# Five places in a step for the chains beside an attention pipeline, each chain with places of its own

**Trace summary.** The page is one execution under the profiler, slowest core; times in us unless marked ns, Lnnn a source line. Parts: engine busy times, 40 slices in busy tenths (PEclk is TensorE's granted clock), DMA queues, the critical chain, the costliest instruction groups (busy, mean ns, idle before and its releaser), DMA issues.

```text
span 500.5 us, 9555 instructions; the slowest of 8 cores (490.7 to 500.5 us)
## 1 busy us (share of the span) xinstructions
PE 442.3 (88%) x2898; PEld 291.9 (58%) x2898; DVE 327.9 (66%) x713; ACT 292.5 (58%) x698; POOL 135.1 (27%) x252
## 2 busy tenths in 40 slices
PE   8999896998869999899999999999998854769993
PEld 5999785885434445445454454454554421768992
DVE  3698766977668687686777776886893322334451
ACT  4345231123538767778877698777678751435661
POOL 2003040215216112334103243122121051053453
PEclk9999997999999999999999999999999985589997
DMA  8953303312001333001334002359000026133110
GB/s 228 311 193 122 108 1 70 73 37 61 0 1 37 68 73 130 2 2 38 73 68 129 1 2 56 74 154 238 2 1 1 1 61 154 34 72 98 37 32 25
DMA packets 22995, 35.92 MB, mean 72 GB/s; under 512 B 6107, under 2 KB 17276, under 8 KB 22882
## 3 DMA queue, kind: packets, MB, share of 16 engines
q1 hardware_dynamic: 21538, 32.23, 25.0%
q0 software_dynamic: 1408, 3.09, 2.2%
HBM read 23.36 MB, written 6.30 MB: 59 GB/s over the span
## 4 chain that ended last, share of the span: by engine, by line
PE 36%; ACT 6%; issue 6%; DVE 5%; DMA 2%; another core or an unknown queue 1%; POOL 1%; ACTq 0%; DVEq 0%; POOLq 0%
PE ring L696 20%; PE O L696 8%; PE CV L696 7%; ACT P L1081 4%; DMA out<-y_rows,tile_rows 2%; DVE rm L1332 2%; DVE tok_rows L1374 1%; DVE sums L1346 1%; PE CV L877 1%; ACT P L1113 0%; ACT qk L1050 0%; ACT sq L1036 0%; ACT sums L1093 0%; DVE y_rows L1479 0%
## 5 line engine op out<-in xcount | busy, mean ns | idle before, releaser
L1332 DVE TENSOR_REDUCE rm<-ring 120x1 f32<-120x360 f32 x384 | 183.5, 526 | 50.4 <-PE ring L696 46.4
L1081 ACT ACTIVATE P<-ring 120x360 f32<-120x360 f32 x384 | 152.3, 474 | 45.8 <-PE ring L696 45.0
L696 PE MATMUL ring<-big 128*120 128x360 bf16 (+1 forms) x384 | 101.0, 330 | 10.0 <-DMA big<-parts 4.4
L696 PE MATMUL ring<-stack_second 96*120 96x360 bf16 (+1 forms) x384 | 97.8, 329 | 3.8 <-ACT P L1081 2.2
L696 PEld LDWEIGHTS ring<-big 128*120 128x120 bf16 (+1 forms) x384 | 48.7, 133 | 50.6 <-issue 25.4
L696 PEld LDWEIGHTS ring<-stack_second 96*120 96x120 bf16 (+1 forms) x384 | 47.7, 132 | 50.3 <-issue 32.1
L1631 POOL CAST rmp<-rm 120x6 bf16<-120x6 f32 x96 | 22.5, 235 | 137.7 <-DVE rm L1341 111.6
L1113 ACT ACTIVATE P<-ring,b 128x120 f32<-128x120 f32 x104 | 29.1, 367 | 23.1 <-PE ring L696 19.5
L696 PE MATMUL O<-P,v_second 120*32 120x360 f32 x384 | 39.0, 478 | 2.9 <-ACT P L1081 2.9
L1731 POOL DMA_INDIRECT out<-y_rows,tile_rows x26 | 25.8, 993 | 50.6 <-DVE y_rows L1482 38.4
L696 PE MATMUL O<-P,v_first 120*32 120x360 f32 x384 | 39.0, 478 | 0.2 <-ACT P L1081 0.2
(11 more groups left out here) (158 smaller groups left out, 587.9 us busy)
## 6 DMA issues: line engine op xcount, KB each, us to landing
raw<-x SPq DMA_DIRECT2D x12, 570.0 KB, 5.2
big<-parts SPq DMA_DIRECT2D x96, 45.0 KB, 2.1
stack_second<-parts SPq DMA_DIRECT2D x96, 45.0 KB, 2.1
w<-c_w SPq DMA_DIRECT2D x16, 256.0 KB, 3.7
big<-w_conv SPq DMA_DIRECT2D x6, 448.0 KB, 10.5
tile_rows<-sorted_rows SPq DMA_DIRECT2D x5, 483.8 KB, 7.2
sorted_rows<-c_empty SPq DMA_DIRECT2D x1, 1935.0 KB, 12.2
sorted_rows<-c_empty SPq DMA_DIRECT2D x1, 1209.4 KB, 16.5
```

The lines of the kernel that those rows point to most:

```text
L696: return nc.tensor.matmul(out_ap, lhsT, rhs, start=start, stop=stop, skip_group_check=True, **kw)
L1081: nc.scalar.activation(P[n % NP][:, j % 2, :], half(use)[0:KB, :], ACT.Exp, scale=SCALE).then_inc(read[slot(use)], 1)
L1332: nc.vector.tensor_reduce(rm[u % 2][:, n // 2, n % 2:n % 2 + 1], half(use)[0:KB, :], AX.X, ALU.max).then_inc(read[slot(use)], 1)
```

**Starting point.**

- time, median of three: 504.26 us
- profiled execution, span of its slowest core: 500.5 us
- TensorE busy: 442.3 us (88%)
- VectorE busy: 327.9 us (66%)
- ScalarE busy: 292.5 us (58%)
- GpSimd busy: 135.1 us (27%)
- row maxima (VectorE, x384): 183.5 us, 526 ns each
- exponentials (ScalarE, x384): 152.3 us, 474 ns each

**Computes.**

```python
h = conv7x7_stride3(x, W) + b                     # 16 x 720 tokens x 128
h = h + attn(layernorm(h))                        # 8 heads of 16, rotary q and k, softmax, out projection
n = layernorm(h)                                  # inside the last layer, on n:
o = softmax(q @ k.T / 4) @ v @ Wo + bo
t = layernorm2(n + o)
e, w = argmax(softmax(t @ gate)), max(softmax(t @ gate))
out = h + w * (gelu(t @ W1[e] + b1[e]) @ W2[e] + b2[e])
```

**Patch.** The one list of two places per step becomes five: after each of the four score products (0 to 3) and at the step's end (4). Each of the five chains gets its own table on every engine. The maxima of all units go through one table of counts per step (`MAX_AHEAD` before the first score product, `MAX_MORE` after it), the rows that go into the stack and the four operations on the softmax sums (evacuate, spread, invert, scale) have a step and a place each. In the convolution the first maximum product moves from tap 105 to tap 108, its 36 maxima go over 43 taps instead of 44, the value projections move some taps, and lists name the order of VectorE and ScalarE. No operation is added or left out.

```diff
-FIRST_AT = {..., "v.0": 21, "v.1": 23}
+FIRST_AT = {..., 'v.0': 24, 'v.1': 25}
-MAX0_AT, MAX0_TAPS, MAX0_FIRST = IMAGE_TAPS + 28, 44, 36
-ROWS_AFTER = 12
+MAX0_AT, MAX0_TAPS, MAX0_FIRST = 108, 43, 36
+ROWS_AFTER = 15
-AHEAD = (0, 0, 2, 4, 0, 3, 0, 0)
-ROW_LAG = 2
-MAX_STEPS = ((OWN_STEPS, 10),) + ((1, 10), (0, 10)) * 4
+GLOBAL_STEPS = UNITS * STEPS
+MAX_AHEAD = ((4, 1), (11, 2), (12, 1), (13, 1), (22, 1), (24, 2), (28, 1), (33, 1), (36, 4), (38, 1), (39, 2), (44, 1), (57, 1),
+ (60, 3), (62, 1), (65, 1), (79, 1), (80, 1))
+MAX_MORE = ((6, 5, 4, 5, 5, 5, 6, 5, 4, 5, 3, 1), (1, 5, 5, 5, 4, 4, 5, 5, 5, 5, 4, 0), (5, 4, 5, 6, 4, 2, 5, 4, 4, 4, 1, 0),
...
+ROWS_AT = ((None, None, None, (4, 4)), ((6, 4), (8, 4), (11, 4), (13, 4)), ((17, 4), (19, 4), (22, 4), (25, 0)),
...
+def maxima_table():
+    order = [(0, n) for n in range(MAX0_FIRST, MAXIMA)] + [(u, n) for u in range(1, UNITS) for n in range(MAXIMA)]
+    ahead, table, at = dict(MAX_AHEAD), [], 0
+    for g in range(GLOBAL_STEPS):
+        early, late = ahead.get(g, 0), MAX_MORE[g // STEPS][g % STEPS]
+        table.append((order[at:at + early], order[at + early:at + early + late]))
+        at += early + late
...
 PE_AT (one chain of each, the others alike)
-    {"out.0": (-5, 1), "mean.0": (-2, 1), "var.0": (-1, 1), "q.0": (1, 0), "k.0": (2, 0), "out.1": (2, 1),
-     "mean.1": (3, 0), "var.1": (3, 1), "v.0": (6, 1), "q.1": (5, 0), "k.1": (5, 1), "v.1": (7, 0)},
+    (0, 1): {"out.0": (-5, 4), "var.0": (-1, 4), "mean.0": (-2, 4), "q.0": (1, 1), "k.0": (2, 3), "out.1": (2, 4),
+             "var.1": (3, 4), "mean.1": (3, 1), "v.0": (6, 4), "q.1": (5, 1), "k.1": (5, 4), "v.1": (7, 2)},
+    (1, 1): {"out.0": (-5, 3), "mean.0": (-2, 4), "var.0": (-1, 4), "q.0": (1, 1), "k.0": (2, 1), "out.1": (3, 0),
+             "mean.1": (3, 1), "var.1": (4, 1), "v.0": (6, 4), "v.1": (7, 2), "q.1": (5, 0), "k.1": (6, 1)},
...
+PLACES = 5
+SUMS_AT = (((6, 3), (7, 1), (8, 1), (8, 4)), ((12, 2), (13, 1), (13, 1), (13, 4)), ((18, 3), (19, 1), (20, 3), (21, 4)),
...
 tensor engine
                     for j in range(GH):
                         scores(u, s, j)
                         for of, n in more[j:j + 1]:
                             maxima(of, n)
-                        if j == 1:
-                            chain_steps(u, s, 0)
+                        chain_steps(u, s, j)
...
-                    chain_steps(u, s, 1)
+                    chain_steps(u, s, 4)
 scalar engine
-                    exps(u, s, 0)
-                    exps(u, s, 1)
-                    if u and s == 1:
-                        invert_sums(u - 1, 1)
-                    if s == NB + 2:
-                        invert_sums(u, 0)
-                    chain_steps(u, s, 0)
-                    exps(u, s, 2)
-                    exps(u, s, 3)
...
+                    for j in range(GH):
+                        exps(u, s, j)
+                        for of, g in sums_in("evac", u, s, j):
+                            evac_out(of, g)
+                        for of, g in sums_in("invert", u, s, j):
+                            invert_sums(of, g)
+                        chain_steps(u, s, j)
 vector engine (convolution; each number is the maximum behind which it stands)
-                if n == 6:
-                    low_rows(14)
-                    combine(16)
-                elif n == 12:
-                    low_rows(15)
-                    combine(17)
-                elif n == 18:
-                    low_rows(16)
-                elif n == 24:
-                    low_rows(17)
-                elif n == 29:
-                    fold(1)
+                in_convolution(DVE_BETWEEN.get(n, ()))
+DVE_BETWEEN = {2: ('rows.14',),
+ 6: ('combine.16',),
+ 10: ('rows.15',),
+ 12: ('combine.17',),
+ 17: ('rows.16',),
+ 24: ('rows.17',),
+ 29: ('fold.1',)}
 vector engine (attention)
-                    for of, n in more[:2]:
-                        reduce_rows(of, n)
...
-                    chain_steps(u, s, 0)
-                    for of, n in more[2:]:
-                        reduce_rows(of, n)
-                    chain_steps(u, s, 1)
+                    for place in range(PLACES):
+                        for of, n in more[place:place + 1] if place < GH else more[GH:]:
+                            reduce_rows(of, n)
+                        for of, g in sums_in("spread", u, s, place):
+                            spread_sums(of, g)
...
+                        chain_steps(u, s, place)
 gpsimd engine (places 0 and 4 only)
+                    chain_steps(u, s, (0,))
...
                     for of, j in heads_of(*next_max(u, s)):
                         row_max_parts(of, j)
-                    chain_steps(u, s)
...
+                    chain_steps(u, s, (4,))
```

More of the change, by code:

```diff
@@ L172 @@
 PIECES = ("q", "qp", "k", "kp", "v")
-FIRST_AT = {"mean.0": 3, "mean.1": 3, "var.0": 7, "var.1": 9, "q.0": 12, "qp.0": 12, "k.0": 13, "kp.0": 14,
-            "q.1": 16, "qp.1": 17, "k.1": 18, "kp.1": 19, "v.0": 21, "v.1": 23}
+FIRST_AT = {'mean.0': 3,
+ 'mean.1': 3,
+ 'var.0': 7,
+ 'var.1': 9,
+ 'q.0': 12,
+ 'qp.0': 12,
+ 'k.0': 13,
+ 'kp.0': 14,
+ 'q.1': 16,
+ 'qp.1': 17,
+ 'k.1': 18,
+ 'kp.1': 19,
+ 'v.0': 24,
+ 'v.1': 25}
+DVE_EARLY = ('weights.0', 'rows.0', 'weights.1', 'rows.1', 'combine.2', 'weights.2', 'add', 'rows.2', 'combine.3', 'weights.3',
[5 rows of a table added]
+DVE_BETWEEN = {2: ('rows.14',),
[5 more added lines that the diff above has]
+ 29: ('fold.1',)}
+DVE_LATE = ('even.1', 'odd.1')
+ACT_EARLY = ('rows.9', 'shared.0', 'rows.10', 'rows.11', 'inverse.0', 'inverse.1', 'rows.12', 'high.0', 'middle.0', 'high.1',
+ 'middle.1', 'rows.13', 'rows.14', 'rows.15', 'rows.16', 'rows.17', 'shared.1', 'head.0', 'head.1', 'head.2')
 CONSTS_AT = IMAGE_TAPS + 2
-MAX0_AT, MAX0_TAPS, MAX0_FIRST = IMAGE_TAPS + 28, 44, 36
-ROWS_AFTER = 12
+MAX0_AT, MAX0_TAPS, MAX0_FIRST = 108, 43, 36
+ROWS_AFTER = 15
 EARLY_RING = 4
@@ L190, in first_max @@
     return range(lo * MAX0_FIRST // MAX0_TAPS, hi * MAX0_FIRST // MAX0_TAPS)
-AHEAD = (0, 0, 2, 4, 0, 3, 0, 0)
-ROW_LAG = 2
-MAX_STEPS = ((OWN_STEPS, 10),) + ((1, 10), (0, 10)) * 4
+GLOBAL_STEPS = UNITS * STEPS
+MAX_AHEAD = ((4, 1), (11, 2), (12, 1), (13, 1), (22, 1), (24, 2), (28, 1), (33, 1), (36, 4), (38, 1), (39, 2), (44, 1), (57, 1),
+ (60, 3), (62, 1), (65, 1), (79, 1), (80, 1))
+MAX_MORE = ((6, 5, 4, 5, 5, 5, 6, 5, 4, 5, 3, 1), (1, 5, 5, 5, 4, 4, 5, 5, 5, 5, 4, 0), (5, 4, 5, 6, 4, 2, 5, 4, 4, 4, 1, 0),
+ (0, 4, 3, 3, 4, 5, 4, 3, 4, 5, 5, 0), (4, 5, 6, 5, 6, 4, 3, 5, 5, 4, 0, 0), (0, 4, 4, 4, 5, 3, 5, 5, 5, 4, 4, 0),
+ (4, 5, 5, 5, 5, 5, 4, 4, 4, 4, 1, 0), (0, 0, 0, 0, 0, 0, 0, 0, 0, 0, 0, 0))
+ROWS_AT = ((None, None, None, (4, 4)), ((6, 4), (8, 4), (11, 4), (13, 4)), ((17, 4), (19, 4), (22, 4), (25, 0)),
+ ((28, 4), (30, 4), (33, 4), (35, 4)), ((40, 4), (46, 4), (46, 4), (49, 0)), ((53, 4), (54, 4), (56, 4), (59, 4)),
+ ((64, 0), (66, 4), (69, 4), (72, 0)), ((76, 4), (78, 4), (81, 4), (83, 4)))
 def heads_table():
@@ L214, in first_heads, with heads_in @@
     return FIRST_HEADS.get(t, [])
-def next_max(u, s):
[L219 to L227, removed]
+def maxima_table():
[5 more added lines that the diff above has]
+        at += early + late
+    assert at == len(order)
+    return table
+MAXIMA_TABLE = maxima_table()
+def next_max(u, s):
+    return MAXIMA_TABLE[u * STEPS + s]
 def heads_of(*maxima):
     return [(u, n // HEAD_MAXIMA) for some in maxima for u, n in some if n % HEAD_MAXIMA == HEAD_MAXIMA - 1]
[L235 to L239, removed]
+def heads_in(u, s, place):
+    return [(of, j) for of, at in enumerate(ROWS_AT) for j in range(GH) if at[j] == (u * STEPS + s, place)]
 def first_chain(t):
@@ L250, in first_chain @@
             yield step, int(hf)
[L253 to L258, removed]
+CHAINS = ((1, 0), (0, 1), (1, 1), (0, 2), (1, 2))
 def unit_stacked(u):
@@ L267, in chain_no @@
     return l * B + i
-PE_AT = (
[12 rows of a table removed]
-)
-DVE_AT = (
[8 rows of a table removed]
-)
-ACT_AT = (
[11 rows of a table removed]
[L306 to L314, removed]
+PE_AT = {
[15 rows of a table added]
+}
+DVE_AT = {
[12 rows of a table added]
+}
+ACT_AT = {
[13 rows of a table added]
+}
+POOL_AT = {
+    (1, 0): {"normalise.0": (0, 4), "normalise.1": (3, 4), "rest.0": (5, 4), "rest.1": (5, 4), "low.0": (6, 4),
+             "low.1": (6, 4)},
+    (0, 1): {"normalise.0": (-2, 4), "rest.0": (3, 4), "normalise.1": (2, 4), "low.0": (4, 4), "rest.1": (6, 4),
+             "low.1": (7, 0)},
+    (1, 1): {"normalise.0": (-1, 0), "rest.0": (2, 4), "normalise.1": (3, 0), "low.0": (3, 4), "rest.1": (5, 4),
+             "low.1": (7, 0)},
+    (0, 2): {"normalise.0": (1, 4), "normalise.1": (4, 4)},
+    (1, 2): {"number.0": (-13, 4), "normalise.0": (-11, 4), "scatter.0": (-3, 0), "scatter.1": (2, 4)},
+}
+PLACES = 5
+SUMS_AT = (((6, 3), (7, 1), (8, 1), (8, 4)), ((12, 2), (13, 1), (13, 1), (13, 4)), ((18, 3), (19, 1), (20, 3), (21, 4)),
[5 rows of a table added]
 DVE_SCALES = UNITS - 1
```

(208 more changed lines are left out.)

**After the run.** The kernel now needs 1.4% less time.

The changed kernel takes 496.7 us (median of four runs) beside 503.45 us for the kernel before; the ratio is 0.9855, with a 95% interval from 0.9806 to 0.9904, so it is 1.45% faster. The profiled execution's slowest core has a span of 496.3 us.

What follows compares the result with a forecast made beforehand. It took TensorE to bound the kernel nearly everywhere; 504.3 us less 3 in the convolution and 3.5 in the attention gave about 497.8 us, with 490 to 505.5 us as the range.

Steps and rivals of the forecast that it cites:

- The bound: Nearly everywhere in the kernel: TensorE bounds it, so reordering can save only TensorE's idle time and what a low clock costs.
- The convolution, predicted at 3 us: First maximum product moved from tap 105 to 108: shorter stop and perhaps no low clock, together 3 us saved.
- a stop cut from 4.39 to about 2.8 us: Convolution, TensorE waiting for the DMA that stacks the first image: nine products ahead instead of six shorten it.
- the low clock behind it: Convolution, 79.75 to 86 us: it cost about 3 us of work; half, 1.5 us, counted as saved.
- The attention, predicted at 3.5 us: Eight attention stretches hold some 14 us of idle TensorE; a quarter, 3.5 us, was expected back.
- The way to be slower: Attention: chain steps placed before inputs are ready double TensorE's idle time, adding 12 us, 513 us; slower by over 0.5%: 0.17.
- The tail, predicted at nothing: Behind the attention: the order stays in the main as before, so no saving was counted.

**Why the time came out as predicted, and where the steps to it missed.**

**The main cause.** The kernel became 1.45% faster (ratio 0.9855; medians 503.45 and 496.7 us) by two parts of the change that add up, and not by the five places for the chains, which give it its name. The new order in the convolution alone (first maximum product three taps later, value projections and rows later, VectorE's splits spread among the maxima) gives 0.9901 (0.9838 to 0.9964), and the last exponential of the attention comes 4.2 us earlier. The new counts of maxima per step and the steps of their rows alone give 0.9952 (0.9907 to 0.9996) and 5.0 us there. With both, the new places of the softmax sums, and every chain step back at its place of before, the ratio is 0.9867 (0.9808 to 0.9926) and the last exponential 8.4 us earlier; the intervals do not tell this from the 0.9855 of the whole change, whose last exponential is 7.0 us earlier.

**Luck in the sum.** The prediction of 497.8 us counted on 3 us in the convolution and 3.5 in the attention, 6.5 in all; 496.7 us was measured, with the last exponential 7.0 us earlier. But the convolution gave more than its term (4.8 us behind the first row maximum) and the attention less (2.2 us), so the sum fits because two misses of opposite sign nearly cancel.

**The bound.** The prediction took TensorE's order of work as the bound, and idle time of TensorE and its low clock as all there is to save. The runs fit this up to the last unit: the counts stayed, row maxima and exponentials kept their durations within 1 ns, and the gain lies where waits of TensorE became shorter or its clock fell less.

**The convolution, predicted at 3 us (1.5 for a stop cut from 4.39 to about 2.8 us, 1.5 for the low clock behind it).** The stop became 2.90 us, and the granted clock from 76 to 90 us rose from a mean of 0.77 over the cores to 0.91. What a low clock costs is read from the changed kernel's own cores, which run the same program. Busy time from 76 to 90 us of cores 1, 0 and 3; the clock is the third number from the end:

```profile
76.00:90.00 14.00, 11.13 (x67) 10.40 (x67) 12.25 (x17) 2.81 (x3) 0.97 (x1) 1.00 0.34 71
...
76.00:90.00 14.00, 11.11 (x58) 10.31 (x57) 11.68 (x17) 2.31 (x2) 0.00 (x0) 0.88 0.37 72
...
76.00:90.00 14.00, 11.14 (x50) 10.38 (x50) 9.48 (x12) 2.31 (x2) 1.56 (x1) 0.76 0.32 67
```

At clocks of 1.00, 0.88 and 0.76 the stretch from the first row maximum to the last tap takes 29.0, 30.2 and 31.4 us on these cores. So 0.12 of clock cost 1.2 us, and the rise from 0.77 to 0.91 is worth about 1.4 us, near the predicted 1.5. The Trainium skill's page "TensorE: Matmul & The Clock Gate", section "HAM oscillation — how this bites in real kernels", describes this pattern, a wait for a DMA that leaves the work behind it at half rate, and counts half of the throttled time as lost. The trace agrees with the pattern; by its count 0.12 of 14 us would be an estimate of 1.7 us, and the cores show 1.2. VectorE is busy 12.25 us of the 14 at full clock and 9.48 at the lowest, so a faster TensorE likely meets it sooner and loses a part again; no run shows this.

The term missed a part. That stretch shrank by 4.8 us, not 3. (The stacking DMA ends the stop in both kernels and the first row maximum comes at much the same time, 69.6 us behind the first product beside 70.1, so three taps done ahead of it are three fewer behind it.) Its parts are read from cores with the same mean clock. At 0.76 it takes 34.8 us in the kernel before, 32.9 with only the first maximum product three taps later, and 31.3 with the whole convolution part; at 0.88 it takes 33.9, 31.9 and 30.3. So three taps taken out of the stretch gave 1.9 to 2.0 us and not 1.5; the new order of VectorE behind that, with the later value projections and rows, gave 1.6 us that the prediction did not count; and with 1.4 us of clock the three add up to the 4.8 within 0.2 us. VectorE's order without the shift gains nothing (35.0 us beside 34.7), and the shift without the order gains 1.4 us at the last exponential and nothing that the measured time resolves (ratio 0.9993), as TensorE then waits 1.3 us for GpSimd's split behind the convolution. Together they give 4.2 us there.

**The attention, predicted at 3.5 us by maxima spread over eleven steps and finer places for the chains.** It gave 2.2 us over all units, a gain of 6.4 us in units 0 to 6 less a loss of 4.3 us in the last, which the prediction did not count. Of the two means it named, the finer places did not pay: putting them all back costs 1.1 us in the first unit and 0.2 in the next six, and returns 3.3 us in the last. The new counts of maxima did, together with something that the prediction did not name, the steps at which their rows are evacuated. They act most in the first unit (49.6 to 46.2 us with them alone), where TensorE stood idle for 4.8 of 35 us before. On one core, 1.7 us of it comes from the fourth step, where rows now come a step later and the wait of TensorE for a bank falls from 1.4 to 0.3 us, and 1.1 us from the last step, which holds three maximum products instead of five.

**The way to be slower, chain steps placed ahead of their inputs,** was named for every stretch, with 12 us in all. It happened, but on the whole only in the last unit, which went from 26.1 to 30.4 us. There TensorE stands 2.15 us at an output product for GpSimd's scaling on every core, and on six of the eight cores the granted clock falls behind it, to a mean of 0.66 over 5 us on core 0. That fall costs about 1.6 us (29.6 to 29.7 us for the last unit on the three of cores 0 to 3 with it, 28.0 on the one without). Putting that product later gained 1.3 us in the mean, but only 0.3 at the same clock; the rest is that the clock then fell on four cores only and that core 7 took 31.0 us instead of 34.8. The new places of the softmax sums cost 1.0 us: with them and every chain step at its old place the last unit takes 27.1 us, and with the old sums and convolution too 26.1, which the new convolution alone also leaves at 26.1. And the first loads of expert numbers into ScalarE's registers, now in the last step ahead of the third exponential and before behind the units, hold the last two exponentials back, in the timeline of ScalarE on core 0:

```profile
396.79 1.96 ACT L1142 ACTIVATE P<-ring 120x360 f32<-120x360 f32 x5
399.77 0.83 ACT L1142 ACTIVATE P<-ring 120x360 f32<-120x360 f32 x2 [1.02 <-PE O L759]
```

The 1.02 us lie between those loads' start and end; no run took them away alone, so this is read from the trace and not shown by an experiment. A further part of the loss lies on three of cores 4 to 7, whose next to last step takes 3.2 to 5.3 us where it took 1.5; its cause stays open.

**The tail, predicted at nothing,** takes 19.3 us from the last exponential to the experts' first product and 67.4 us from there to the end, beside 19.7 and 67.8 us before.

**What to carry to other kernels.**

When an order is changed in many places at once, count the starts of one regular operation, here the exponentials, stage by stage and core by core: that shows gains and losses of 1 us that busy shares and the slowest core's time hide. Where the granted clock differs from core to core, compare cores at the same clock: seen so, an order that seemed neutral (35.0 beside 34.7 us) cost 0.7 to 0.9 us, and a place that seemed to gain 1.3 us gained 0.3. A step moved earlier on an in-order engine pays only if its input is ready there; check what releases it, above all in the last unit, where the old places of the chains were worth 3.3 us. A stop that is cut may show its worth only with a second change behind it, here 1.4 us alone and 4.2 with the rest of the convolution's order, so such changes are also tested together and not only one by one.

**What the runs showed that was not expected.**

The changed kernel's cores, equal in program, reach their last exponential 388.4 to 394.4 us behind their first product, and yet end between 480.8 and 496.3 us: most of what sets the slowest core arises behind the attention, and differs by core, as the time from the experts' first product to the end alone goes from 63.3 to 73.7 us. The other surprise is that with only the first maximum product moved three taps later the granted clock fell a second time on four of eight cores, beginning between 114 and 119 us, behind a wait of TensorE of 1.3 us for GpSimd, and at that place on none with the kernel before, where that wait was 0.3 us.
